# Expert lookup by one-hots: numbers split in mid-search, 16 of 32 one-hots on ScalarE ahead of the query copy, output ahead of the scores

## What was changed

ScalarE makes the low one-hots 16 to 31 (before: 24 to 31), and does so between scaling the queries of tile i+1 and moving their transposes (before: behind the move of the scores). VectorE makes one-hots 0 to 15 of the low part (before: 0 to 23). It splits the numbers of tile i-1 into low and high part within the search of tile i, behind the first match_replace, under a semaphore of its own for the high part (before: behind the search). VectorE's one-hots now wait for the scatter of the tile before. On TensorE the output matmuls of i-2 stand ahead of the transposes and scores of i+1 (before: behind them).

```diff
@@ -1224,7 +1224,7 @@
     HC = H // CH * SLOTS
     F = CH * P
     LO, HI = 32, 4
-    BY_ACT = (24, 32)
+    BY_ACT = (16, 32)
     SPLIT = 2
     UPSCALE = 4096.0
     G, TG = 4, 32
@@ -1265,7 +1265,7 @@
         ps_in, ps_k = ps[:, 7, :], ps[:, 7, 0:4 * PK]
         S = ctx.enter_context(semaphores(nc, "pr_", """consts_in k_step k_norm k_root k_ready k_T k_blk x_in xr_in x_var x_rstd x_norm x_T x_Tc
              q_mm q_sq q_rough q_rstd q_norm q_T q_Tc q_sqT sims norms n_max n_rough n_rstd s_ready s_taken sv_ready si_ready sif_ready svs_ready one_ready
-             cand_ready candi_ready cand_exp ranked fi_masked fi_ready cm_ready best_exp w_masked w_add w_sum w_ready fi_T w_T fi_c w_part lo_ready apart_step hots_act onehots
+             cand_ready candi_ready cand_exp ranked fi_masked fi_ready cm_ready best_exp w_masked w_add w_sum w_ready fi_T w_T fi_c w_part lo_ready hi_ready apart_step hots_act onehots
              scat wE_ready inner gelu g_ready out_mm o_ready stored f_step t_step h_step a_step1 a_step2 p_step0 p_step1 p_step2 w_step w_whole whole"""))
         HEAD, LOOP, LAST = -2, 2, 62
 
@@ -1539,11 +1539,11 @@
                         queries(i + 1)
                     if has(i, -1):
                         turn_w(i - 1)
+                    if has(i, -2):
+                        output(i - 2)
                     if has(i, 1):
                         turn_q(i + 1)
                         scores(i + 1)
-                    if has(i, -2):
-                        output(i - 2)
                     if has(i, -1):
                         scatter(i - 1)
                     if has(i, 1):
@@ -1649,13 +1649,14 @@
                         move_w(i - 1)
                     if has(i, 1):
                         scale_q(i + 1)
+                    if has(i, -1):
+                        one_hots(i - 1)
+                    if has(i, 1):
                         move_q(i + 1)
                     if has(i, 0):
                         powers(i)
                     if has(i, 1):
                         move_s(i + 1)
-                    if has(i, -1):
-                        one_hots(i - 1)
                     if has(i, 1):
                         root_n(i + 1)
                     if has(i, 0):
@@ -1696,7 +1697,7 @@
                 v.wait_ge(S["k_T"], 1)
                 nc.vector.tensor_copy(kblk[:, :], ps_k).then_inc(S["k_blk"], 1)
 
-                PF, PT, PH = 3, 11, 2
+                PF, PT, PH = 3, 11, 1
 
                 def gate(st, column):
 
@@ -1735,6 +1736,8 @@
                     for r in range(R):
                         last = nc.vector.match_replace(sw[:, r, :], sv[:, r, 0:8], s[:, r, :], TAKEN)
                     last.then_inc(S["s_taken"], 1)
+                    if has(t, -1):
+                        parts(t - 1)
                     v.wait_ge(S["s_taken"], t + 1)
                     gate(st, 3)
                     for r in range(R):
@@ -1778,13 +1781,17 @@
                     v.wait_ge(S["w_add"], t + 1)
                     nc.vector.reciprocal(wsum[:, :], wsum[:, :]).then_inc(S["w_sum"], 1)
 
+                def parts(t):
+                    v.wait_ge(S["fi_c"], t + 1)
+
+                    after(v, S["hots_act"], t)
+                    nc.vector.tensor_scalar(lo[:, :], fi[:, :], LO - 1, None, ALU.bitwise_and).then_inc(S["lo_ready"], 1)
+                    nc.vector.tensor_scalar(hi[:, :], fi[:, :], 5, None, ALU.logical_shift_right).then_inc(S["hi_ready"], 1)
+
                 def hots(t):
                     h = Steps(v, S["h_step"], PH * t)
-                    v.wait_ge(S["fi_c"], t + 1)
-
-                    after(v, S["hots_act"], t)
-                    nc.vector.tensor_scalar(lo[:, :], fi[:, :], LO - 1, None, ALU.bitwise_and).then_inc(S["lo_ready"], 1)
-                    h.link(nc.vector.tensor_scalar(hi[:, :], fi[:, :], 5, None, ALU.logical_shift_right))
+                    v.wait_ge(S["hi_ready"], t + 1)
+                    after(v, S["scat"], t)
                     for e in range(HI):
                         nc.vector.tensor_scalar(oh_hi[:, e, :], hi[:, :], float(e), None, ALU.is_equal)
                     for e in range(BY_ACT[0]):
@@ -1816,6 +1823,8 @@
                         norm_x(i + 2)
                     if has(i, 0):
                         best(i)
+                    elif has(i, -1):
+                        parts(i - 1)
                     if has(i, -1):
                         hots(i - 1)
                     if has(i, -2):
```

More of the change, by code:

```diff
@@ L1779, in total @@
                     nc.vector.reciprocal(wsum[:, :], wsum[:, :]).then_inc(S["w_sum"], 1)
-                def hots(t):
-                    h = Steps(v, S["h_step"], PH * t)
+                def parts(t):
                     v.wait_ge(S["fi_c"], t + 1)
@@ L1786, in hots @@
                     nc.vector.tensor_scalar(lo[:, :], fi[:, :], LO - 1, None, ALU.bitwise_and).then_inc(S["lo_ready"], 1)
-                    h.link(nc.vector.tensor_scalar(hi[:, :], fi[:, :], 5, None, ALU.logical_shift_right))
+                    nc.vector.tensor_scalar(hi[:, :], fi[:, :], 5, None, ALU.logical_shift_right).then_inc(S["hi_ready"], 1)
+                def hots(t):
+                    h = Steps(v, S["h_step"], PH * t)
+                    v.wait_ge(S["hi_ready"], t + 1)
+                    after(v, S["scat"], t)
                     for e in range(HI):
```

## The program it belongs to

```python
q = (hidden_states @ Wq.T + bq).reshape(b, s, H, QD)          # H=8 heads, QD=64
q = layernorm(q) * ln_g + ln_b
s0 = einsum('bshq,eq->bshe', l2norm(q[..., :32]), l2norm(keys0))   # 64 keys each
s1 = einsum('bshq,eq->bshe', l2norm(q[..., 32:]), l2norm(keys1))
sc0, ix0 = top_k(s0, 16); sc1, ix1 = top_k(s1, 16)
cs = (sc0[..., :, None] + sc1[..., None, :]).reshape(b, s, H, 256)
ci = (ix0[..., :, None] + ix1[..., None, :]).reshape(b, s, H, 256)
fs, pos = top_k(cs, 16); fi = take_along_axis(ci, pos, -1)   # expert numbers
w = softmax(fs)
inner = einsum('bsd,bshkd->bshk', hidden_states, expert_down[fi])
out = einsum('bshk,bshko->bso', gelu(inner) * w, expert_up[fi])
```

## Where the time went without the edit

| | |
|---|---|
| median of 3 runs | 3607.02 us (3602.01 to 3609.18) |
| the profiled execution: time, span | 3606.36 us, 3604.7 us |
| busy over the span | PE 63%, DVE 72%, ACT 42%, POOL 46% |
| a stretch in the last stage, 2800 to 3000 us | DVE 184.93, PE 117.99, ACT 115.85, POOL 108.60 us of 200; granted clock 0.55 |
| one pass there (root of the norms on POOL at 2827.36, then at 2856.07 us) | 28.71 us |
| VectorE's 24 one-hots of one pass, in the chain of waits (2818.83 us) | 3.25 us |
| GpSimd's expert numbers of one pass: start of the last sum, its time | 2831.19, 0.21 us |

### Its profile

The page is one execution under the profiler, slowest core; times in us unless marked ns, Lnnn a source line. Parts: engine busy times, 40 slices in busy tenths (PEclk is TensorE's granted clock), DMA queues, the critical chain, the costliest instruction groups (busy, mean ns, idle before and its releaser), DMA issues.

```text
span 3604.7 us, 87653 instructions
## 1 busy us (share of the span) xinstructions
PE 2266.0 (63%) x25233; PEld 1729.0 (48%) x25233; DVE 2603.5 (72%) x18240; ACT 1506.9 (42%) x4538; POOL 1668.7 (46%) x4422
## 2 busy tenths in 40 slices
PE   9996677588666355453555665655556556556564
PEld 3444566478556244342444444444444444444443
DVE  0004999555111477775899999999999999999997
ACT  0001323131111244442555555555555565555554
POOL 0001333133688444543455555555555555555554
PEclk9997877697788655555555555555555555555555
DMA  8771222221233110010000000000000000000000
GB/s 323 294 291 42 66 70 68 67 67 53 51 75 67 27 31 27 27 31 27 7 7 7 7 7 8 7 7 7 7 7 7 8 7 7 7 7 7 7 7 9
DMA packets 164122, 166.70 MB, mean 46 GB/s; under 512 B 42981, under 2 KB 148759, under 8 KB 159961
## 3 DMA queue, kind: packets, MB, share of 16 engines
q1 hardware_dynamic: 146745, 147.99, 12.4%
q0 software_dynamic: 17312, 17.92, 2.5%
HBM read 130.64 MB, written 35.18 MB: 46 GB/s over the span
## 4 chain that ended last, share of the span: by engine, by line
POOL 16%; PE 12%; ACT 11%; DVE 7%; issue 5%; POOLq 1%; DMA 0%; SPq 0%; DVEq 0%; ACTq 0%
PE pr_ps L1486 6%; ACT pr_apart L1633 4%; POOL pr_gblk L1425 3%; ACT pr_q L1586 3%; ACT pr_oh_lo L1636 2%; POOL pr_fis L1369 2%; POOL pr_wgs L1369 2%; PE pr_ps L1478 2%; PE pr_ps L1517 1%; ACT pr_qT L1592 1%; POOL pr_fis L1379 1%; POOL pr_wgs L1387 1%; DVE pr_cw L1759 1%; PE pr_ps L1533 1%; DVE pr_cw L1770 1%
## 5 line engine op out<-in xcount | busy, mean ns | idle before, releaser
L1517 PE MATMUL pr_ps<-pr_w_hi,pr_oh_lo 128*32 128x8 f16 x16640 | 268.9, 205 | 254.2 <-ACT pr_oh_lo L1636 235.8
L1517 PEld LDWEIGHTS pr_ps<-pr_w_hi,pr_oh_lo 128*32 128x32 f16 x16640 | 264.4, 158 | 268.5 <-issue 247.9
L1348 POOL TENSOR_TENSOR pr_nln<-pr_nrm 128x16 f32<-128x16 f32 x65 | 13.8, 212 | 634.0 <-ACT pr_nrm L1566 634.0
L1478 PE MATMUL pr_ps<-pr_ident,pr_q 128*128 128x128 f32 x260 | 72.3, 434 | 334.5 <-ACT pr_q L1586 334.5
L1486 PE MATMUL pr_ps<-pr_kblk,pr_qT 128*128 128x256 f32 x520 | 243.0, 649 | 56.4 <-ACT pr_qT L1592 56.4
L143 PE MATMUL em_ps<-em_x,em_w 128*128 128x512 f32 x576 | 254.3, 600 | 8.3 <-DMA em_x<-in_x_main 8.3
L1486 PEld LDWEIGHTS pr_ps<-pr_kblk,pr_qT 128*128 128x128 f32 x520 | 163.9, 330 | 117.2 <-ACT pr_qT L1592 82.5
L1791 DVE TENSOR_SCALAR pr_oh_lo<-pr_lo 128x256 f16<-128x256 uint16 x1560 | 219.0, 228 | 0.0
L1478 PEld LDWEIGHTS pr_ps<-pr_ident,pr_q 128*128 128x128 f32 x260 | 46.6, 218 | 358.5 <-issue 331.3
L1633 ACT ACTIVATE pr_apart<-pr_lo,pr_minus 128x256 f16<-128x256 uint16 x520 | 213.8, 501 | 0.0
L1734 DVE FIND_INDEX8 pr_si<-pr_sv,pr_s 128x8 uint32<-128x64 f32 x1040 | 203.5, 219 | 0.0
(11 more groups left out here) (328 smaller groups left out, 7489.9 us busy)
## 6 DMA issues: line engine op xcount, KB each, us to landing
em_x<-in_x_main SPq DMA_DIRECT2D x16, 2560.0 KB, 13.5
em_x<-in_x_main SPq DMA_DIRECT2D x16, 1536.0 KB, 7.0
mx_w_e<-in_w_ffn SPq DMA_DIRECT2D x16, 578.0 KB, 4.1
a_x<-h SPq DMA_DIRECT2D x64, 130.0 KB
a_xr<-h SPq DMA_DIRECT2D x64, 130.0 KB
h<-a_h SPq DMA_DIRECT2D x64, 130.0 KB
em_x<-in_x_main SPq DMA_DIRECT2D x16, 512.0 KB, 3.9
h<-em_tok POOLq DMA_DIRECT2D x16, 260.0 KB, 9.9
```

Source lines behind the costliest of these rows:

```text
L1478: last = nc.tensor.transpose(ps_qT[:, j * P:(j + 1) * P], q[:, j * P:(j + 1) * P], ident[:, :])
L1517: last = nc.tensor.matmul(ps_w[g * 32:(g + 1) * 32, u * HI * SPLIT:(u + 1) * HI * SPLIT], oh_lo[:, :, c], w_hi[:, :, :, c].rearrange("p a ...
```

## Timing with the edit

New time over old: 1.0811, so slower.

| | before | after |
|---|---|---|
| median | 3608.1 us (3602.01 to 3610.26, 4 runs) | 3901.6 us (3892.87 to 3903.09, 4 runs) |
| the profiled execution's span | 3604.7 us | 3891.2 us |

The ratio is 1.0811, with a 95% interval of 1.0790 to 1.0832.

The account below looks back on a forecast made before the run. The prediction took a one-pass ring through four engines as the bound: its terms sum to 33.7 us against 28.7, 5.0 more a pass, times 65 about 325 us, giving 3930 us, range 3865 to 3990.

Parts of the forecast that it names:

- the ring after the change: One-pass ring through norms, ranking, GpSimd, scaling, sixteen one-hots, query copy, score and norm matmuls: 33.7 us against 28.7.
- GpSimd's own numbers: On GpSimd, ending 2.2 us behind the ranking before the change; claimed to come earlier against it, with no wait counted.
- The sixteen one-hots: ScalarE's one-hots between scaling and query copy: claimed 2 x (3.29 + 1.91) = 10.4 us a pass.
- The score and norm matmuls: TensorE's matmuls behind the query copy, 2845.6 to 2850.9 us: claimed 5.3 us of the ring.
- Norms and ranking: VectorE from taking the norms to the end of ranking, 2824.08 to 2829.3 us: claimed 5.2 us.
- the forecast of 325 us more: Whole kernel: 5.0 us more a pass, times 65, about 325 us.
- the place as the reason: ScalarE's doubled one-hots stand ahead of the copy on which the scores wait; hidden transposes take only about 1.3 us.
- the norms having little slack: Before the change, norm matmuls end at 2850.9 us; VectorE's norms one pass after 2824.08 would come at 2852.8.
- the two-pass ring through the scatter: Ring of two passes through the scatter, taken as setting the pace before the change, a pass of 28.7 us.
- The rival that did not come: Norms do not bind, one-hots hide during VectorE's search, 1.1 us a pass come off: about 3535 us; chance of faster 0.06.

## Looking back

### Why the time came out as predicted, and for which reason

**The main cause.** Eight one-hots moved from VectorE, where their 1.1 us a pass were worth nothing, to ScalarE, where their 4.8 us (9.9 for sixteen, 5.1 for eight) lie on a ring that every tile goes round. With all of the change kept but ScalarE making eight one-hots and not sixteen, the kernel took 3579.76 us; with sixteen, 3901.6 us; one pass took 28.19 and 32.98 us, 4.79 more. With eight of VectorE's one-hots left out of the kernel before and nobody making them, it took 3603.95 us, a ratio of 1.0002 (0.9992 to 1.0011).

**Right: the ring after the change, and its length.** The prediction laid a ring of one pass through the norms, the ranking, GpSimd, the scaling, the one-hots, the query copy and the scores, and gave it 33.7 us against 28.7, 5.0 more. The trace has VectorE waiting for the norms in every pass (427.9 us in all) and a pass of 32.98 us against 28.50, 4.47 more. It counted no wait for GpSimd's own numbers, and in the pass that was followed they were done 0.7 us before they were needed.

**Somewhat off: three terms.** The sixteen one-hots took 9.9 us, not 10.4: the one large ScalarE operation grew from 1.91 us for 2048 elements a partition to 3.62 for 4096, and not to 3.82; the sixteen small ones took 6.50 us from first start to last end, not 6.58, and the rows of successive operations overlap by 0.1 to 0.2 us, which the sum did not take off. The score and norm matmuls took 4.2 and 4.9 us in two passes that follow each other, not 5.3. Norms and ranking, with the way to GpSimd, took 5.5 and not 5.2. So the forecast of 325 us more came out somewhat above the 293.5 measured.

**Wrong: the place as the reason.** The prediction named the doubling and the place together, but let the ring close because the one-hots now stand ahead of the copy on which the scores wait, with the norms having little slack. With the sixteen one-hots put back behind the move of the scores, the kernel took 3918.39 us, no less than 3901.6; and eight ahead of the copy took 3579.76 us, less than the 3611.84 of eight in the old place. The place is a gain of 17 to 32 us. The prediction's own sum already pointed that way: with eight one-hots, half of its 10.4 us, its ring is 33.7 - 5.2 = 28.5 us, no longer than a pass before.

The two places close different rings, and by the rows their lengths are nearly equal. Ahead of the copy, the one-hots cover the transposes on TensorE (1.3 us in which ScalarE stood idle), and the move of the scores (1.1), the root of the norms (0.4) and GpSimd's root and numbers (4.2) are no longer on the ring, 7.0 us in all; the norm matmuls (1.1) and VectorE's norms and ranking (5.5) come onto it, 6.6 us. That is 0.4 us a pass, an estimate of about 26 us over 64 passes. No run changed one of these terms alone.

**Missed: the ring before.** The prediction listed only the two-pass ring through the scatter as today's pace. The trace shows another: behind the move of the scores came the eight one-hots, then the root of the norms, then GpSimd's root and numbers, and these, not the ranking, released GpSimd's next masked numbers, its first step behind the ranking; 28.8 us in all, with the one-hots' 5.1 us in it. So the change did not bring the one-hots into a ring, it doubled a term that was on one in either place. The forecast came out because the difference of the two rings was taken from measured lengths, 33.7 against the measured pass of 28.7, whatever held that pass. That it came out without knowing this ring is partly luck: it needed only the ring's length, and that was measured.

**The rival that did not come.** The way to a faster kernel was that VectorE's 1.1 us a pass come off. VectorE was busy for 184.93 of 200 us and still did not set the pace: it waited in every pass for the scatter, and what was taken from it came back as waits for TensorE, 1.0 us a pass when eight of its one-hots were left out of the kernel before. The Trainium skill ("Perfetto Trace Analysis", section "Identifying the Most-Contended Engine") takes the engine with the highest occupancy as the one to optimize first; and the Trainium skill (same page, section "Optimizing Scalar/DVE Operations") says that offloading from a saturated VectorE to ScalarE may make sense. Here VectorE's 92% was the highest occupancy, and lightening it alone gave nothing.

**The price of one one-hot on either engine.** VectorE makes one in 0.135 us (24 in 3.25). On ScalarE sixteen take 9.9 us, 0.62 each, as each is made in two operations: 0.40 for the distance (6.35 us from the end of the scaling, for sixteen) and 0.22 for its share of the relu. The Trainium skill ("ScalarE: Activation LUTs", section "Rules for kernel authors") advises VectorE for relu and additions, up to about 3 times faster per element in bf16 for operations with one source; the trace, in fp16, has 2.9 times for the distance against VectorE's comparison and 4.6 times for the whole one-hot. The Trainium skill (same page, section "What ACT_TABLE_LOAD costs") gives ScalarE 0.833 ns an element, and the trace agrees: (3.62 - 1.91) us over 2048 further elements is 0.83 ns.

**What stays open.** With the split in mid-search (and VectorE's wait for the scatter that goes with it) and the early output alone, the kernel took 3611.84 us, a ratio of 1.0023 (1.0013 to 1.0033); the source of that 0.2% was not sought. Whether fewer than eight one-hots ahead of the copy would be faster still was not tried.

### What to carry to other kernels

An engine that is busy 92% of the time can still have nothing to give: before moving work off it, follow the chain of waits round one whole pass, from an instruction to the same instruction of the next tile, and see on which engine's segment each step lies. Here work that was off the ring on one engine and on a ring on the other cost its full time on the new one, 4.6 to 4.8 us a pass, though that engine was busy for only 58% of the time, and another slot in its order gave little back, since both slots lay on a ring. Number and place are two changes; tried apart, here the place was worth 17 to 32 us and the number cost over 300.

### What the runs showed of the hardware

TensorE's clock differs from pass to pass at the same point of the code. Before the scores of two successive passes of the changed kernel TensorE stood idle for 9.47 us each time, and the granted clock was at its lower level, 0.50 (1.2 GHz), from 2813 to 2824 and from 2846 to 2857 us. The stretches of scores and norms behind it, in two parts each (start and end, length, busy us of each engine, granted clock, DMA):

```profile
2824.50:2827.80 3.30, 3.27 (x10) 2.68 (x10) 0.00 (x0) 1.06 (x2) 0.00 (x0) 0.56 0.07 20
2827.80:2828.70 0.90, 0.90 (x13) 0.88 (x15) 0.00 (x0) 0.74 (x2) 0.00 (x0) 1.00 0.00 0
...
2857.20:2860.90 3.70, 3.69 (x10) 2.97 (x10) 0.00 (x0) 1.05 (x2) 0.00 (x0) 0.50 0.06 18
2860.90:2862.10 1.20, 1.20 (x13) 1.18 (x15) 0.00 (x0) 1.07 (x2) 0.00 (x0) 0.74 0.00 0
```

In the first pass the clock rose to 2.4 GHz (1.00) before 2827.80 us; in the second it was still 0.50 up to 2860.90 us and rose after that. The same eight score and eight norm matmuls took 4.2 and 4.9 us, so 0.7 us of the pass hung on when it rose.
